# A graph network on one core: rows of edges loaded as 96 partitions and the rest, and the norm between two edge layers in groups of four tiles

**Trace summary.** One profiled execution on the slowest core, in us unless ns is written; L12 is line 12 of the kernel. 1 busy time (PEld: TensorE's weight loads), 2 busy tenths in 40 slices (PEclk: granted clock), 3 DMA queues, 4 the chain that ended last, 5 costly groups with the idle time before them and its releaser, 6 DMA issues. The chain is left out here.

```text
span 6239.5 us, 90775 instructions
## 1 busy us (share of the span) xinstructions
PE 4667.4 (75%) x25783; PEld 3126.0 (50%) x25784; DVE 2634.3 (42%) x6089; ACT 1472.9 (24%) x2786; POOL 3137.0 (50%) x3319
## 2 busy tenths in 40 slices
PE   5555555555555548888888888888899799999998
PEld 3444444444444435555555555555444444444444
DVE  6666666666666554444444444444312300000000
ACT  4211111111111123333333333333211211111000
POOL 3577777777777727777777777776000000000000
PEclk9555555555555568888888888888799899999999
DMA  6333333322333324444344434443345365555554
GB/s 218 110 94 94 94 94 94 92 87 84 93 94 94 105 80 125 132 133 133 125 131 133 133 123 133 133 133 96 136 159 162 99 200 191 187 193 190 192 193 150
DMA packets 337345, 817.56 MB, mean 131 GB/s; under 512 B 126590, under 2 KB 147633, under 8 KB 321059
## 3 DMA queue, kind: packets, MB, share of 16 engines
q1 hardware_dynamic: 217996, 516.64, 24.6%
q0 software_dynamic: 105568, 215.74, 12.7%
q10 hardware_dynamic: 13696, 84.07, 3.6%
HBM read 701.15 MB, written 114.23 MB: 131 GB/s over the span
## 5 line engine op out<-in xcount | busy, mean ns | idle before, releaser
L1388 POOL DMA_INDIRECT parts<-scratch_table,parts x1616 | 1541.2, 954 | 588.0 <-issue 480.1
L970 POOL DMA_INDIRECT parts<-scratch_table,parts x1616 | 1527.7, 945 | 554.5 <-issue 491.9
L185 PE MATMUL e_win<-parts 128*128 128x64 f32 x3232 | 783.0, 424 | 987.5 <-DMA parts<-scratch_table,parts 980.4
L185 PEld LDWEIGHTS e_win<-parts 128*128 128x128 f32 x3232 | 720.2, 328 | 1058.0 <-issue 1027.7
L1759 PE MATMUL c_sums<-ring,parts 128*128 128x512 bf16 (+1 forms) x3822 | 790.4, 368 | 21.0 <-ACT parts L2055 17.7
L1496 DVE TENSOR_TENSOR parts<-e_p,parts 128x512 f32<-128x512 f32 x404 | 279.4, 691 | 1160.5 <-PE e_p L1439 961.7
L185 PEld LDWEIGHTS e_win<-e_onehot,e_msg 128*128 128x128 f32 x3232 | 476.2, 211 | 245.3 <-issue 214.8
L1759 PEld LDWEIGHTS c_sums<-ring,parts 128*128 128x128 bf16 x3822 | 361.7, 98 | 430.1 <-issue 27.0
L1419 PE MATMUL e_p<-h,we 64*128 64x512 f32 x808 | 282.8, 772 | 365.7 <-DMA h<-in_edge_T 361.6
L222 DVE TENSOR_SCALAR parts<-e_iota,dst_rel,weight 128x64 f32<-128x64 f32 x1616 | 443.0, 335 | 254.8 <-issue 254.2
L1426 PE MATMUL e_p<-parts,we 128*128 128x512 f32 x808 | 518.0, 728 | 3.2 <-DVE parts L1503 2.9
(11 more groups left out here) (259 smaller groups left out, 4614.7 us busy)
## 6 DMA issues: line engine op xcount, KB each, us to landing
ring<-scratch_counts SPq DMA_DIRECT2D x336, 896.0 KB, 4.7
h<-in_time_rows SPq DMA_DIRECT2D x101, 1024.0 KB
parts<-scratch_table,parts POOLq DMA_INDIRECT x3232
h<-in_edge_T SPq DMA_DIRECT2D x101, 512.0 KB, 3.9
scratch_counts<-h ACTq DMA_DIRECT2D x12, 3136.0 KB
scratch_counts<-type_mem ACTq DMA_DIRECT2D x12, 3136.0 KB
scratch_table<-type_mem SPq DMA_DIRECT2D x33, 512.0 KB, 2.7
scratch_table<-parts SPq DMA_DIRECT2D x16, 512.0 KB
```

Of the source, the lines that this page charges most:

```text
L185: last = nc.tensor.matmul(win[:, 0:W], rows[:, j, :], onehot[:, j, :], start=(j == 0), stop=(j == J - 1))
L970: pool.indirect_dma_start(rows[:, half * NB + b, j, :], None, A["table0"], bass.IndirectOffsetOnAxis(ap=staged[:, half, b * J + j:b * J + ...
L1388: pool.indirect_dma_start(rows[:, half * NB + b, j, :], None, A["table1"], bass.IndirectOffsetOnAxis(ap=staged[:, half, b * J + j:b * J + ...
```

**Old kernel.**

- median of the runs: 6237.64 us
- the profiled execution, its time: 6241.27 us
- its span, first to last instruction: 6239.5 us
- set-up block: 0 to about 187 us
- first edge loop: to 2225.7 us
- block between the layers: 2225.7 to 2306.7 us
- second edge loop: to about 4345 us
- third and fourth layer: to the end

**Reference program.**

```python
edge_index = jnp.stack([src, dst])
h = jnp.maximum(_layernorm(x, axis=-1), 0.0)
x = x + _L0_gnn_ref(h, L0_gnn_weight, L0_gnn_gate_weight, edge_weight1, src, dst, edge_type_8)
h = jnp.maximum(_layernorm(x, axis=-1), 0.0)
x = x + _L1_gnn_ref(h, edge_index, edge_attr_64, edge_weight, ...)
h = jnp.maximum(_layernorm(x, axis=-1), 0.0)
x = x + _L2_gnn_ref(h, edge_index, edge_type_9, 6250, ...)
h = jnp.maximum(_layernorm(x, axis=-1), 0.0)
x = x + _L3_gnn_ref(h, edge_index, ...)
```

**Modification.** Two things are changed. In the set-up, `dst_rows` and `later` are loaded by two DMAs each, one of 96 partitions (`EVEN`) and one of the rest, and the waits count the added DMAs. In the block between the layers, each engine's program now loops over groups of four tiles. The sums of group `u + 1` are turned while group `u` is worked on; DVE adds the relu of the turned sums to `x` straight from PSUM; ACT's squares go tile by tile and add up their own sum (`accum_out`); ACT's relu takes `rstd` as its scale; POOL adds `h` to `x`; each group is stored when it is done.

```diff
+EVEN = ROUNDS // 16 * 16
...
-                    sp.dma_start(dst_rows, A["dst_rows"].rearrange("(p k) e -> p (k e)", k=NB)).then_inc(s_rows, 16)
+                    by_round = A["dst_rows"].rearrange("(p k) e -> p (k e)", k=NB)
+                    for part in (slice(0, EVEN), slice(EVEN, ROUNDS)):
+                        sp.dma_start(dst_rows[part, :], by_round[part, :]).then_inc(s_rows, 16)
...
-                    sp.dma_start(later[0:full, :], flat_dst[LIMIT:LIMIT + full * span]
-                                 .rearrange("(p e) -> p e", e=span)).then_inc(s_later, 16)
+                    by_later = flat_dst[LIMIT:LIMIT + full * span].rearrange("(p e) -> p e", e=span)
+                    for part in (slice(0, EVEN), slice(EVEN, full)):
+                        sp.dma_start(later[part, :], by_later[part, :]).then_inc(s_later, 16)
...
-                    dve.wait_ge(s_rows, 16)
+                    dve.wait_ge(s_rows, 32)
...
-                    dve.wait_ge(s_later, 32)
+                    dve.wait_ge(s_later, 48)
...
-                sp.wait_ge(s_out, QUADS)
-                sp.dma_start(A["table1"].rearrange("(t p) d -> p t d", p=P), h[:, :, :]).then_inc(s_store, 16)
-                sp.wait_ge(s_store, 16)
+                for u in range(QUADS):
+                    sp.wait_ge(s_out, u + 1)
+                    sp.dma_start(of(A["table1"].rearrange("(t p) d -> p t d", p=P), u), of(h, u)).then_inc(s_store, 16)
+                sp.wait_ge(s_store, 16 * QUADS)
+
+            @block.gpsimd
+            def _(pool):
+                for u in range(QUADS):
+                    pool.wait_ge(s_h, u + 1)
+                    nc.gpsimd.tensor_tensor(of(x, u), of(x, u), of(h, u), ALU.add).then_inc(s_xh, 1)
 
             @block.tensor
             def _(pe):
...
+                def turn_sums(q):
                     if q >= 2:
...
+                        pe.wait_ge(s_x, q - 1)
                     for i, t in enumerate(quad(q)):
                         last = nc.tensor.transpose(pT[:, q % 2, i * P:(i + 1) * P],
                                                    acc[:, t * P:(t + 1) * P], ident[:, :])
                     last.then_inc(s_T, 1)
...
+                turn_sums(0)
+                for u in range(QUADS + 3):
+                    if u + 1 < QUADS:
+                        turn_sums(u + 1)
+                    v = u - 2
+                    if 0 <= v < QUADS:
+                        pe.wait_ge(s_h, v + 1)
+                        if v >= 2:
+                            pe.wait_ge(s_hT, v - 1)
+                        for i, t in enumerate(quad(v)):
+                            last = nc.tensor.transpose(pU[:, v % 2, i * P:(i + 1) * P], h[:, t, :], ident[:, :])
                         last.then_inc(s_U, 1)
...
+                    w = u - 3
+                    if 0 <= w:
+                        if w == 0:
+                            pe.wait_ge(s_w, 128)
+                        pe.wait_ge(s_hT, w + 1)
+                        if w >= 2:
+                            pe.wait_ge(s_out, w - 1)
+                        for i, t in enumerate(quad(w)):
+                            last = nc.tensor.matmul(pO[:, w % 2, i * D:(i + 1) * D],
+                                                    hT[:, w % 2, i * P:(i + 1) * P], wn1a[:, :],
                                                     start=True, stop=True)
                         last.then_inc(s_prod, 1)
 
             @block.scalar
             def _(act):
...
+                for u in range(QUADS + 3):
+                    v = u - 1
+                    w = u - 3
+                    if 0 <= w:
+                        n = len(quad(w)) * P
+                        act.wait_ge(s_U, w + 1)
+                        if w >= 2:
+                            act.wait_ge(s_prod, w - 1)
+                        nc.scalar.activation(hT[:, w % 2, 0:n], pU[:, w % 2, 0:n], ACT.Copy).then_inc(s_hT, 1)
+                    if 0 <= v < QUADS:
+                        act.wait_ge(s_var, v + 1)
+                        nc.scalar.activation(of(std, v), of(var, v), ACT.Sqrt).then_inc(s_std, 1)
+                    if u < QUADS:
+                        act.wait_ge(s_centered, u + 1)
+                        for i, t in enumerate(quad(u)):
+                            last = nc.scalar.activation(square[:, u % 2, i, :], h[:, t, :], ACT.Square,
+                                                        accum_out=ssq[:, t:t + 1])
+                        last.then_inc(s_ssq, 1)
+                    if 0 <= v < QUADS:
+                        act.wait_ge(s_rstd, v + 1)
+                        for t in quad(v):
+                            last = nc.scalar.activation(h[:, t, :], h[:, t, :], ACT.Relu, scale=rstd[:, t:t + 1])
+                        last.then_inc(s_h, 1)
 
             @block.vector
             def _(dve):
...
+                for u in range(QUADS + 4):
+                    if u < QUADS:
+                        n = len(quad(u))
+                        dve.wait_ge(s_T, u + 1)
+                        nc.vector.scalar_tensor_tensor(of(x, u), pT[:, u % 2, 0:n * D].rearrange("p (t d) -> p t d", d=D),
+                                                       0.0, of(x, u), ALU.max, ALU.add).then_inc(s_x, 1)
+                    v = u - 1
+                    if u < QUADS:
+                        dve.wait_ge(s_x, u + 1)
+                        nc.vector.tensor_reduce(of(mean, u), of(x, u), AXX, ALU.add).then_inc(s_sum, 1)
+                    if 0 <= v < QUADS:
+                        dve.wait_ge(s_ssq, v + 1)
+                        nc.vector.tensor_scalar(of(var, v), of(ssq, v), 1.0 / D, EPS, ALU.mult, ALU.add).then_inc(s_var, 1)
+                    if u < QUADS:
+                        dve.wait_ge(s_sum, u + 1)
+                        nc.vector.scalar_tensor_tensor(of(h, u), of(mean, u).unsqueeze(2).to_broadcast([P, n, D]), -1.0 / D,
+                                                       of(x, u), ALU.mult, ALU.add).then_inc(s_centered, 1)
+                    if 0 <= v < QUADS:
+                        dve.wait_ge(s_std, v + 1)
+                        nc.vector.reciprocal(of(rstd, v), of(std, v)).then_inc(s_rstd, 1)
+                    w = u - 4
+                    if 0 <= w:
+                        n = len(quad(w))
+                        dve.wait_ge(s_prod, w + 1)
+                        dve.wait_ge(s_xh, w + 1)
+                        nc.vector.tensor_tensor(of(h, w), pO[:, w % 2, 0:n * D].rearrange("p (t d) -> p t d", d=D),
+                                                bn1_row[:, :].unsqueeze(1).to_broadcast([P, n, D]),
+                                                ALU.add).then_inc(s_out, 1)
 
 
         with ExitStack() as st:
```

More of the change, by code:

```diff
@@ L1192, in bass_gnn @@
             hT = sbuf(st, "h1T", [P, 2, NCH])
-            relu_sum = sbuf(st, "relu_sum", [P, 2, 4, D])
             pT = psum(st, "p1T", [P, 2, BANK])
@@ L1196, in bass_gnn, with of @@
             pO = psum(st, "p1O", [P, 2, BANK])
-            s = norm_sems(st, "n1")
-            s_w, s_T, s_relu, s_x, s_U, s_hT, s_prod, s_out, s_store, s_xh, s_w2 = (
-                sem(st, f"n1_{n}") for n in ("w", "T", "sum_relu", "x", "U", "hT", "prod", "out", "store", "xh", "w2"))
+            (s_w, s_w2, s_T, s_x, s_sum, s_centered, s_ssq, s_var, s_std, s_rstd, s_h, s_U, s_hT, s_prod, s_xh,
+             s_out, s_store) = (
+                sem(st, f"n1_{n}") for n in ("w", "w2", "T", "x", "sum", "centered", "ssq", "var", "std", "rstd", "h",
+                                             "U", "hT", "prod", "xh", "out", "store"))
             st.callback(clear_semaphores)
             block = st.enter_context(nc.Block())
+            def of(tile, u):
+                return tile[:, quad(u)[0]:quad(u)[-1] + 1]
             @block.sync
@@ L1252, in _ @@
             def _(act):
-                for q in range(QUADS):
-                    n = len(quad(q))
-                    act.wait_ge(s_T, q + 1)
-                    if q >= 2:
-                        act.wait_ge(s_x, q - 1)
-                    nc.scalar.activation(relu_sum[:, q % 2, 0:n, :],
-                                         pT[:, q % 2, 0:n * D].rearrange("p (t d) -> p t d", d=D),
-                                         ACT.Relu).then_inc(s_relu, 1)
-                norm_scalar(act, s, h)
@@ L1262, in _ @@
-                for q in range(QUADS):
-                    n = len(quad(q)) * P
-                    act.wait_ge(s_U, q + 1)
-                    if q >= 2:
-                        act.wait_ge(s_prod, q - 1)
-                    nc.scalar.activation(hT[:, q % 2, 0:n], pU[:, q % 2, 0:n], ACT.Copy).then_inc(s_hT, 1)
+                for u in range(QUADS + 3):
[21 more added lines that the diff above has]
+                        last.then_inc(s_h, 1)
@@ L1269, in _ @@
             @block.vector
             def _(dve):
-                for q in range(QUADS):
-                    tiles = slice(quad(q)[0], quad(q)[-1] + 1)
```

(17 more changed lines are left out.)

18 lines of the change are left out of this document (removed).

**Effect.** Change in run time: -0.78%.

The changed kernel takes 6189.91 us (median of 4 runs, 6184.65 to 6190.99), beside 6237.07 us for the kernel before (4 runs on the same chip, 6236.14 to 6240.86). The ratio is 0.9922 with a 95% interval of 0.9909 to 0.9935: 41 to 57 us less, 47.2 in the medians. The forecast was 6192.9 us, 44.8 us less, with a range from 6184 to 6211. The profiled execution of the changed kernel took 6190.27 us, with a span of 6188.5 us.

The account below looks back on a forecast made before the run. Barrier-separated stages, with POOL pacing the untouched edge loops; set-up 14.8 plus between-loops 30.0 gives 44.8 us gained, from the 6237.64 us median to 6192.9 us; own range 6186 to 6200, wider range 6184 to 6211.

Parts of the forecast that it names:

- The row loads: Set-up: 96 rows spread over 16 DMA engines, SP is no longer held; gain 14.8 us, range 11 to 16.5.
- PE's 0.85 us: Set-up: DVE's further wait at 86.90 for a PE that had stood still; 0.85 us, expected to go too.
- The stretch between the loops: Between the edge loops: groups of four tiles overlap across engines, 49.1 us against 79.1; gain 30.0 us, bounds 22 to 34.
- the group period: Between the loops: time per group of four tiles, 3.3 us, between ACT's 3.1 and PE's 3.6 at half clock.
- DVE's list: Between the loops: DVE's work for one full group, 3.26 us less 0.09 at four places, 2.9 us.
- The accumulator: Between the loops: ACT's four accumulating squares per group take 1.28 us, bounds 1.1 to 1.9.
- Rival two: Between the loops: accumulating squares cost 0.8 us each, ACT's period is 5.0, 19 us lost; 6212 us, chance 0.08.
- POOL's add: Between the loops: one 128x512 add per group on POOL, about 1.1 us, hidden.
- Rival four: Between the loops: POOL's add sets the pace; all gain gone from an add of 7.0 us upwards; chance 0.03.
- Rival one: Between the loops: POOL's add holds up DVE's centring, stretch 8 us longer; 6201 us, chance 0.15.
- Rival three: Set-up: 96 rows stay on one engine or another transfer holds SP, only 30 us remain; 6208 us, chance 0.08.
- The edge loops: Both edge loops: untouched, given zero gain, as long as now within a microsecond or two.

Follow-up runs that it names:

- 15.6 with this part alone: Kernel before with only the two row loads cut at 96 rows: 6223.03 us, ratio 0.9976.
- 32.2 with this part alone: Kernel before with only the new stretch between the edge loops: 6206.37 us, ratio 0.9948.
- the two runs made for it: Changed kernel with POOL's add made to start with DVE's sums: 6192.84 us; that kernel with `var` moved ahead of the sums: 6195.41 us.
- two did so here unmeant: Changed kernel with squares summed on DVE: 6196.68 us; with early table load, one relu on POOL and DVE's output moved ahead of the sums: 6192.79 us.

**Why the prediction was right, point by point.**

- **The row loads: right, 14.75 us forecast, 15.1 by the trace, 15.6 with this part alone.** The fourth tile's turn came at 66.03 (65.87 forecast), the marks at 73.11 (73), and PE's 0.85 us went with the pause as assumed: the shift is 13.74 us at the fourth tile and 14.69 at the marks, and from 66 to 78 us PE now has its full clock (1.00, then 0.70). The four writes took 10.66 us and started at 30.08, within what I named. One number was wrong and fitted by luck: an engine alone moves 27 GB/s, not a sixteenth of 295, so 101 rows by themselves need 31 us, not 45. The list took 38 us beside other traffic, and so my 45 came near the 40 that I set it beside. The share of 0.16 was read rightly: from 55 to 60 us it is 0.14 in the kernel before and 0.08 in the changed one, which has only the gathers, and one engine is 0.06. The lower end of my range does not follow from its terms, since 16.5 and 36 us give 6185 and 36 is more than the bound of 34; nothing hung on it.
- **The stretch between the loops: the mechanism right, the size short: 30.0 forecast, 32.9 by the trace, 32.2 with this part alone; bounds 22 to 34.** The term that was mis-sized is the group period. I took 3.3 us, between ACT's 3.1 and PE's 3.6 at 1.2 GHz; it is 2.95. ACT's list runs in 0.48 + 0.09 + 1.17 + 1.17 = 2.91 us, as I had subtracted too little for instructions that overlap. PE ran at 1.2 GHz for the first 13.1 us of the stretch only, with turns of sums and of `h` behind it, and at 2.4 GHz from 2221.2 on; by then DVE had begun five groups, and of the waits of DVE and ACT in them only the very first, for the first turned sums, names PE. So the half clock set no group's pace; the 3.6 us were not put to the test, as the clock rose 1.5 us before the first output and so before PE's list was full. The eleven periods give 11 x 0.35 = 3.9 us, of which a somewhat longer fill and drain take one back: the last output came 43.3 us after the first turn (46.3 forecast), and the last store landed 2.3 us after its issue (2.7).
- **DVE's list: right.** 2.9 us forecast, 2.91 to 2.99 with its waits. **The accumulator: right at 1.28 for four** (1.17 apart), though by another way than "one more operand": the second instruction I had put into the upper bound is there, but hidden. Rival two is out.
- **POOL's add: 1.28 us alone, 1.1 forecast, hidden.** Rival four (7 us) is out.
- **Rival one: the mechanism is real, and the changed kernel escapes it by its timing, which is luck: nothing in the forecast saw to it.** The prediction asked whether DVE would be held; it should have asked who starts first. ACT releases POOL's add some 0.3 us after the centring has begun, so POOL is the one that waits (1.58 and 1.49 instead of 1.28 us), and it is done before the next centring. Started 0.7 us ahead of the centring, it holds DVE up, the centring as I had said (1.08 us instead of 0.69) or `var` ahead of it, which I had not named. By the Trainium skill (SBUF — State Buffer, "SBUF: two separate sides") the one that begins first keeps the other out for its whole instruction: the traces agree both ways but for some 0.14 us: POOL's add grows by 0.30 and 0.21 us where it shares 0.43 and 0.35 with the centring. The sums, one operand, stay untouched. My price of 0.7 us a group was too high: 0.3 us (3.29 and 3.22 instead of 2.95) in the two runs made for it.
- **Rival three: out.** `dst_rows` was the load, and 96 rows did spread.
- **The edge loops: right** within their own scatter, but my sign of "a microsecond or two" was too narrow: they came out 2.8 and 2.3 us shorter, and the scatter is 4 us for the first and 7 for the second (2026.6 to 2033.2) over the fourteen profiles.

**What to carry to other kernels.**

Look at the first dimension of each large load: 101 rows or 97 can put a whole load on one DMA engine, and the price is paid by whoever next needs the issuing queue, here DVE some forty us later. When steps move to POOL, compare the start of its instruction with the start of every DVE instruction near it that was held here: the one with two operands in SBUF, and the small `var` of 128x4. Put POOL's work right behind the large one; a later change that moves either engine (two did so here unmeant) can bring the collision in. Where two engines are both full, taking work from both helped nothing here; the waits suggest that the ring between them must get shorter as well, which no run tried.

**What was not expected of the hardware.**

- An accumulating ACTIVATE of 128x128 is followed by a separate instruction of 0.19 us that reads the accumulator; it adds nothing to the pitch of 0.29 us.
- POOL's add keeps out not only DVE's centring but also a `var` of 128x4 with one operand: 0.80, 0.60 and 1.14 us instead of 0.16, each ending within 0.04 us of POOL's add. The one-operand sums of 128x512 and the reciprocal of 128x4 beside it were not held.
- Two loads that each ride on one DMA engine rode on the same one: from 76 to 88 us 0.06 of the sixteen engines and 27 GB/s, while fifteen stood still.
- A POOL multiply and maximum of 128x128 took 0.71 us, more than half of its 128x512 add (1.28).
